# Layer 5's experts: each expert's rows scattered to its own region and worked through in 63 tiles of 128

**Profiler page.** The page is one execution under the profiler, slowest core; times in us unless marked ns, Lnnn a source line. Parts: engine busy times, 40 slices in busy tenths (PEclk is TensorE's granted clock), DMA queues, the critical chain, the costliest instruction groups (busy, mean ns, idle before and its releaser), DMA issues. The chain is left out here.

```text
span 1965.8 us, 30123 instructions
## 1 busy us (share of the span) xinstructions
PE 1820.6 (93%) x11144; PEld 1406.2 (72%) x11144; DVE 1246.5 (63%) x2606; ACT 1005.6 (51%) x2285; POOL 644.0 (33%) x764
## 2 busy tenths in 40 slices
PE   8998999899999798899999989877999988999997
PEld 6886677788888644688888855666888744555686
DVE  4544676577777846655444464786444667888876
ACT  3213787255555577433333423653333369888542
POOL 1204211233332401222222224443222344888522
PEclk9998898999999989999999999878999998999999
DMA  5003401201011100133333210010223101000011
GB/s 227 28 28 97 109 1 58 86 1 44 1 41 37 39 8 1 37 116 105 105 119 123 105 41 1 1 41 34 94 105 109 54 1 41 1 1 1 1 66 44
DMA packets 25622, 105.57 MB, mean 54 GB/s; under 512 B 3642, under 2 KB 9530, under 8 KB 21508
## 3 DMA queue, kind: packets, MB, share of 16 engines
q1 hardware_dynamic: 23316, 101.87, 15.2%
q0 software_dynamic: 1728, 1.58, 0.6%
q10 hardware_dynamic: 432, 0.20, 0.0%
HBM read 97.56 MB, written 6.07 MB: 53 GB/s over the span
## 5 line engine op out<-in xcount | busy, mean ns | idle before, releaser
L145 PE MATMUL ps<-R 128*128 128x512 f32 (+3 forms) x4944 | 871.4, 340 | 24.1 <-DVE R L151 10.5
L145 PEld LDWEIGHTS ps<-R 128*128 128x128 f32 (+1 forms) x4944 | 738.3, 192 | 142.6 <-issue 19.1
L151 POOL TENSOR_TENSOR R<-W,R 128x768 fp32r<-128x768 f32 (+2 forms) x106 | 182.1, 1723 | 565.4 <-ACT R L2363 421.2
L148 ACT ACTIVATE AR<-AR 128x128 f32<-128x128 f32 (+4 forms) x548 | 265.2, 556 | 124.3 <-DVE AR L162 94.0
L151 DVE TENSOR_TENSOR AR<-ps,AR 128x512 f32<-128x512 f32 (+5 forms) x266 | 137.6, 536 | 207.7 <-PE ps L145 179.3
L2391 ACT CAST R<-AR 128x512 fp32r<-128x512 f32 x148 | 91.7, 621 | 278.4 <-DVE AR L151 249.1
L145 PE MATMUL ps<-W,AR 128*128 128x256 f32 (+3 forms) x1184 | 201.0, 348 | 8.4 <-ACT AR L1554 7.9
L262 PEld LDWEIGHTS ps<-cf,AR 128*128 128x128 f32 (+5 forms) x904 | 115.2, 148 | 107.6 <-issue 48.2
L145 PEld LDWEIGHTS ps<-W,AR 128*128 128x128 f32 (+2 forms) x1184 | 152.3, 163 | 40.0 <-issue 18.6
L165 DVE TENSOR_TENSOR_SCAN AR<-AR,ps 128x512 f32<-128x512 f32 x128 | 154.1, 1216 | 33.3 <-PE ps L262 23.9
L262 PE MATMUL ps<-cf,AR 128*128 128x128 f32 (+5 forms) x904 | 152.6, 288 | 23.4 <-ACT AR L148 10.5
(11 more groups left out here) (206 smaller groups left out, 2159.5 us busy)
## 6 DMA issues: line engine op xcount, KB each, us to landing
W<-in_wts SPq DMA_DIRECT2D x14, 1920.0 KB, 8.3
AR<-shd SPq DMA_DIRECT2D x32, 512.0 KB, 3.5
W<-in_wts SPq DMA_DIRECT2D x4, 2048.0 KB, 8.5
AR<-shd SPq DMA_DIRECT2D x20, 384.0 KB, 3.4
W<-in_wts SPq DMA_DIRECT2D x5, 1280.0 KB, 7.5
AR<-shd SPq DMA_DIRECT2D x20, 256.0 KB, 4.0
W<-in_wts SPq DMA_DIRECT2D x2, 1536.0 KB, 8.5
AR<-shd SPq DMA_DIRECT2D x20, 128.0 KB, 3.8
```

The costliest lines, as they stand in the source:

```text
L145: return self.e.matmul(o, l, r, start=start, stop=stop, skip_group_check=True)
L148: return self.e.activation(o, i, f, bias=bias, scale=scale)
L151: return self.e.tensor_tensor(o, a, b, op)
```

**Timings so far.**

| | us |
|---|---|
| median of 3 runs | 1961.05 |
| the three runs | 1956.74, 1961.05, 1965.94 |
| span of the profiled execution | 1965.8 |
| run nearest to that span (taken as its own time) | 1965.94 |
| mean granted clock of PE, share of full | 0.958 |
| PE busy, of the span | 1820.6 (93%) |

**Computes.**

```python
def _L1_ffn_ref(hidden_states, gate_w, Wg, Wu, Wd, cWg, cWu, cWd):
    ...
    w, sel = _routing(x, gate_w)            # softmax over 32; the 4 largest, divided by their sum
    cw_large = jnp.zeros((T, NUM_EXPERTS), x.dtype).at[rows, sel].add(w)
    cw_small = jnp.zeros((T, NUM_CHUNK), x.dtype).at[rows, sel // GROUP].add(w)
    large = _moe(x, Wg, Wu, Wd, cw_large)   # sum over e of (silu(x Wg[e]) * (x Wu[e]) * cw[e]) Wd[e]
    small = _moe(x, cWg, cWu, cWd, cw_small)
    return (large + SMALL_SCALE * small).reshape(B, S, H)
```

**Change tried.** Layer 5 becomes `DispatchedExperts`. Each expert gets a region of 1024 rows in a DRAM tensor `xs`. A token's four rows are written into its experts' regions, the filled parts of the regions are cut in tiles of 128 rows, and 63 tiles are computed, the most that 4096 rows over 32 experts can fill. A tile's results go to the DRAM tensor `ys`, and each token gathers its four rows from there and sums them by its shares. In parts:

- In layer 4, for each block b of the state: logits and a rank on PE (`pe_logits`, `pe_rank`), the four experts and the rows on DVE (`dve_keep`, `dve_choose`, `dve_slots`), and four indirect transfers of 128 rows of 1 KB on POOL (`pool_scatter`). The rows of blocks 6 and 7 are scattered behind layer 4.
- `dve_table` makes a table with, for each tile, the offset of its large expert's weights, of its small expert's, and its first row.
- All weights of layer 5 lie in SBUF at once: `WL` over the slots of `W` and most of `AR0`, and `AR1`. SP and ACT load them while layers 3 and 4 run and just behind; SP also fills `xs` with zeros (32 transfers of 1 MB) during layer 3.
- A tile: SP reads its row from the table into a register and loads 128 rows; PE turns them (2 transposes); ACT copies; PE makes gate and value as plain float32 products (for each half of the 256 features 192 columns for the large expert and 256 for the small), with the weights' address from two registers that PE itself reads from the table; ACT takes the silu, DVE the product; PE turns it (2 transposes), DVE copies, PE goes down (2 products of 256 columns), ACT copies, SP stores.
- Behind the tiles POOL gathers four rows for each token of a block (4 indirect transfers for each block), DVE sums them in four steps; blocks 6 and 7 are gathered within layer 6, and blocks 4 to 7 summed there.

```diff
@@ layer 4
-                    if v == 33:
-                        e.wait_ge(*T.exped.at(64))
-                        for b in range(5):
-                            layers[5].pe_logits(e, b)
...
+                    if v % 4 == 2 and v >= 14:
+                        layers[5].pe_logits(e, (v - 14) // 4)
+                    if v % 4 == 2 and v >= 18:
+                        layers[5].pe_rank(e, (v - 18) // 4)
...
+                    if r == 4 and b >= 1:
+                        if b >= 2:
+                            layers[5].dve_slots(e, b - 2)
+                        layers[5].dve_keep(e, b - 1)
+                    if r == 6 and b >= 1:
+                        layers[5].dve_choose(e, b - 1)
+                layers[5].dve_slots(e, 6)
+                layers[5].dve_keep(e, 7)
...
+                    if b >= 5:
+                        layers[5].pool_scatter(e, b - 5)
                     if b >= 3:
                         pool_rstd(e, l, b - 3)
@@ layer 5
+            def sp_load(self, e, i):
+                e.wait_ge(*self.T.xupright.at(i - 2))
+                r = nc.values_load(self.tab[i:i + 1, 2:3], engines=[mybir.EngineType.SP], min_val=0, max_val=31 * REGION + 896,
...
+                e.e.dma_start(self.xg[i % 3], xs[bass.ds(r, 128), :]).then_inc(s_xg[i % 3], 16)
...
+                e.wait_ge(s_scat, 16 * 32)
+                e.wait_ge(*T.tabled.at(1))
+                for i in range(3):
+                    self.sp_load(e, i)
+                for s in range(-1, TILES + 2):
+                    if s + 4 < TILES:
+                        self.sp_load(e, s + 4)
+                    if s >= 2:
+                        self.sp_store(e, s - 2)
+                e.wait_ge(*T.down.at(TILES))
...
+            def pe_gate(self, e, i, at):
+                T, x, o = self.T, self.xt[i % 2], self.gates(i)
+                e.wait_ge(*T.xcopied.at(i + 1))
+                e.wait_ge(*T.prod.at(i - 1))
+                for c in range(2):
+                    e.mm(o[:, :, 0:96], x[:, tok(c)], WL[:, bass.ds(at[0] + 192 * c, 192)], c == 0, False)
+                    t = e.mm(o[:, :, 96:224], x[:, tok(c)], AR1[:, bass.ds(at[1] + 256 * c, 256)], False, c == 1)
+                t.then_inc(T.gate.sem, 1)
...
+                self.pe_rank(e, 7)
+                self.pe_totals(e)
+                e.wait_ge(s_large, 16 + 64)
+                e.wait_ge(*T.tabled.at(1))
+                at = {0: self.pe_offsets(0)}
+                self.pe_turn_x(e, 0)
+                for s in range(TILES + 2):
+                    if s == 19:
+                        e.wait_ge(s_late, 32 + 16)
+                    if s < TILES:
+                        self.pe_gate(e, s, at[s])
+                    if s + 1 < TILES:
+                        at[s + 1] = self.pe_offsets(s + 1)
+                    if 1 <= s <= TILES:
+                        self.pe_turn_a(e, s - 1)
+                    if s + 1 < TILES:
+                        self.pe_turn_x(e, s + 1)
+                    if s >= 2:
+                        self.pe_down(e, s - 2, at.pop(s - 2))
...
+            def dve_combine(self, e, b):
...
+                for j in range(4):
+                    t = e.st3(y, G[:, j, :], self.share[:, b, j:j + 1], y if j else X[:, b, :], ALU.mult, ALU.add)
...
+            def pool(self, e):
+                self.pool_scatter(e, 6)
+                self.pool_scatter(e, 7)
+                for b in range(6):
+                    self.pool_gather(e, b)
+                    if 1 <= b < 5:
+                        pool_rstd(e, self.l, b - 1)
@@ layer 6
-                                if m == 0:
-                                    five.pe_last(e)
...
-                                    five.dve_sum(e, m + 4)
+                                    five.dve_combine(e, m + 4)
...
                                 for b in (4 + t, 5 + t):
                                     pool_rstd(e, 5, b)
+                                    if t == 0:
+                                        five.pool_gather(e, b + 2)
```

More of the change, by code:

```diff
@@ L44 @@
 NSEL = 24 + 32 + 25
+RF = {}
+RFN = 0
+for _n, _w in (("thr", 8), ("place", 1), ("row", 1), ("large", 32), ("small", 32), ("region", 32)):
+    RF[_n] = (RFN, RFN + _w)
+    RFN += _w
+RB = {}
+RBN = 0
+for _n, _w in (("tri", 128), ("ones", 128), ("region", 32)):
+    RB[_n] = (RBN, RBN + _w)
+    RBN += _w
+TILES = 63
+REGION = 1024
+LW, SW = 640, 768
 def bits(a):
@@ L91, in constants @@
             sel[32 * part + np.minimum((128 * i + f) // 176, 16), 56 + i, f] = 1.0
-    return cf, bits(cb), al.reshape(128, 4096), bits(sel.reshape(128, NSEL * 128))
+    rf = np.zeros((128, RFN), np.float32)
+    rb = np.zeros((128, RBN), np.float32)
+    ex = np.arange(32)
+    for n, v in (("thr", np.maximum(128.0 * np.arange(8), 0.5) - 1.0 * (np.arange(8) == 0)), ("large", LW * ex),
+                 ("small", SW * (ex // 2)), ("region", REGION * ex)):
+        rf[:, RF[n][0]:RF[n][1]] = v[None, :]
+    rf[:, RF["place"][0]] = p
+    rf[:, RF["row"][0]] = 128 * p
+    rb[:, RB["tri"][0]:RB["tri"][1]] = p[:, None] <= p[None, :]
+    rb[:, RB["ones"][0]:RB["ones"][1]] = 1.0
+    rb[0, RB["region"][0]:RB["region"][1]] = REGION * ex
+    return cf, bits(cb), al.reshape(128, 4096), bits(sel.reshape(128, NSEL * 128)), rf, bits(rb)
 WIN = (((1, 0, 32, 0), (0, 0, 32, 32)),
@@ L188, in build @@
         half = sb("half", [128, 8])
+        with nc.sbuf_tensor("WL", [128, 32 * LW], F32) as WL:
+            pass
         W = sb("W", [128, 3, SLOTW])
@@ L228, in stage @@
             for name, n in counts.items():
[L229 to L232, removed]
+                s = SHARED.get(name, name)
+                if s not in sems:
+                    sems[s], sent[s] = sem("s_" + name), 0
+                made[name] = Signal(sems[s], sent[s])
+                sent[s] += n
             return namedtuple("Stage", made)(**made)
@@ L241, in build @@
         s_sh, s_table = [sem(f"s_sh{i}") for i in range(3)], sem("s_table")
+        s_rf, s_zero, s_large, s_late, s_scat = s_c, s_al, s_n, s_y, sem("s_scat")
+        s_xg, s_yg, s_got = s_sh, s_b, [sem(f"s_got{i}") for i in range(4)]
+        xs = nc.dram_tensor("xs", (32 * REGION, 256), F32).ap()
+        ys = nc.dram_tensor("ys", (128 * TILES, 256), F32).ap()
         sq = nc.dram_tensor("sq", (2, 2, 16, 8, 3, 512), F32).ap()
@@ L2597, in pe @@
             def pe(self, e):
-                T, l, five = self.T, self.l, layers[5]
+                T, l = self.T, self.l
                 e.wait_ge(*loaded(first_chunk[l]))
```

435 lines of the change are left out of this document (344 added, 91 removed).

**Forecast.** Layer 5 was taken as bound by PE alone. The terms, +6 +8 in layer 4, +18 in, 239 for 341, +5 +29 out, sum to -35 us: 1926 against the runs' median, range 1870 to 2000.

**Outcome.** Change in run time: -2.5%.

The changed kernel takes 1913.81 us (median of 4 runs, 1901.31 to 1918.38) against 1962.59 beside it: a ratio of 0.9745, 95% interval 0.9708 to 0.9782. The forecast was 1926, 35 us less than before; measured were 48.8. The sum is right in its sign, and for the reason that it gave: the dense steps are gone from PE, and the tiles in their place take less. That its size came out near is luck in part: one term was 56 us too long, and others together 42 too short.

What follows compares the result with a forecast made beforehand.

Steps and rivals of the forecast that it cites:

- A tile: Layer 5's tile on PE: 3.0 us of array work plus 0.8 exposed register work, 3.8 us; 63 are 239.4.
- PE's list is never far ahead: Tile loop: PE stops before each gate for ACT's copy, so gate products hide only one of two register loads.
- register loads open: Rival, tile loop: both loads and the computations are paid, a tile is 4.9 us, the time 1995; chance 0.20.
- the clock: Rival, tile loop: clock falls to 0.66, 4.55 us in place of 3.0, +97 us, time 2023; chance 0.08.
- Indirect transfers: POOL's 64 scatters and gathers: 1.2 us each, twice the nearest row, bounds 0.586 and 2.3.
- POOL at its upper bound: Rival, POOL's indirect transfers: 2.3 us each in the pauses and layer 4's end, 1966, no change; chance 0.13.
- both prices low: Rival, tiles and POOL: exposed register work 0.2 us, indirect transfer 0.59, -38 and -23, time 1865; chance 0.14.
- Layer 4: Routing woven into layer 4: 6 us more in its middle, 8 at its end where scatters delay norms.
- just fit: Layer 4's middle, POOL: four scatters (4.8), slots (0.7) and factor (0.8) fit in 6.9 us before the norm.
- Into the tiles: From layer 4's complete state to the first gate product: logits, eight scatters, landing and row loads, 18 us.
- Out of the tiles: Last tile to layer 6: 5 us to results landed, then 29 of gathers and norms, POOL setting the pace.
- section on transfers: Zeros in layer 3 and layer 5's weights are free; the last 4.2 MB have until tile 19.

Runs made afterwards that it cites:

- routing behind: Changed kernel with all of layer 5's routing and all 32 scatters moved out of layer 4's loop to stand behind it; 1922.59 us, ratio 0.9788.
- the best version: Changed kernel with layer 8's weights later, norm factor before scatters, DVE's routing at r = 5 and 7, layer 6 gathers before two norm factors; 1875.68 us, 0.9552.
- fixed offsets: Changed kernel without PE's two register loads a tile, weights taken from a fixed expert by tile number (layer 5's outputs wrong); 1905.80 us, ratio 0.9714.
- The edit to POOL's order there: Gathers of blocks 6 and 7 put ahead of blocks 4 and 5's norm factors in layer 6; run on the changed kernel with two other edits, 1887.08 us.
- norm first: Changed kernel with a block's norm factor ahead of the four scatters in POOL's list in layer 4; 1895.73 us, ratio 0.9662.
- busy pause: Changed kernel with eight unread products of 512 columns on PE in the pause ahead of the first tile; 1911.31 us, ratio 0.9715.

**Why the prediction came out right, point by point.**

**A tile.** Forecast 3.8, bounds 3.0 to 5.7; measured 2.82, below the lower bound. This is the step that was most mis-sized. The exposed 0.8 is 0. The prices were near (a load 0.307 and not 0.45, a computation 0.046 and not 0.06); what failed is the overlap. The argument that PE's list is never far ahead, because of the wait for ACT's copy, was wrong: the way down covers that wait, from the fourth tile on the loop shows none, and taking loads and computations away changed nothing. In the array's 3.0 the transposes were too high, 0.16 for 0.11 (0.43 for four in the loop); the pass of 192 columns is 0.165 and was right. The 0.16 misread: the 0.32 us from two transposes to the next product are not all work, the weight loads (PEld) stand idle in them:

```profile
606.07 0.52 PEld L145 LDWEIGHTS ps<-AR 64*128 64x128 f32 x8 [0.17 <-issue]
```

From the first gate to the last way down the forecast had 241.9 (239.4 and 2.5); measured were 186.3: 56 us less. The Trainium skill ("DMA: Bandwidth & Descriptors", Latency and other measured facts) has a floor of about 600 ns for a register load; here it is 307 on PE and 272 on SP, and the measurement decides. The rival *register loads open* is refuted.

**The clock.** In the loop it is 1.00 from 870.70 on and PE does not wait, so the rival *the clock* did not come true, and the rule cited for it is not put to the test here. The pauses on both sides ran at 0.50 to 0.55; PE has only 2.25 and 2.77 us of work in them, so what the lower clock cost is mainly the slow first tiles, some 4 us against the traces with one slow tile (189.38 and 185.4).

**Indirect transfers.** Forecast 1.2 us each; measured from start to start 1.27 for a scatter (842.85 to 844.12) and 1.25 for a gather (1051.10 to 1052.35), of which 0.95 to 0.97 busy. Right; *POOL at its upper bound* falls with it, and *both prices low* with this half (its other half, little exposed, came true).

**Layer 4.** Forecast 6 for the middle (bounds 0 to 16) and 8 for the end (1.5 to 15); measured 5 x 3.27 = 16.4 and 19.78 - 8.75 = 11.0. The end was right in mechanism and place: 8.3 of it is the order of scatters and norm factor. The middle was mis-sized beyond its bound, because the bound was DVE's own added time, 2.0 a block, and a block grew by 3.27. Of this the runs give 0.6 to 0.8 to POOL's order, so the step by which four scatters "just fit" there was wrong too, and 1.75 to the place of DVE's work between two maxima; 0.7 (14.84 - 14.16) is left to the rest of what is woven in. What the lower clock has in these shares is not shown.

**Into the tiles.** Forecast 18, measured 857.88 - 838.81 = 19.1. Right. But the last 4.2 MB of weights, which the forecast called free, are asked for just when the state is complete, and SP asks for the first rows only 854.64 - 851.38 = 3.3 us behind the end of the last scatter:

```profile
838.45 0.39 ACTq L2813 DMA_DIRECT2D WL<-in_gl  x1
...
854.64 17.14 SPq L2510 DMA_DIRECT2D Y<-xs  x7
```

In routing behind, where these weights were asked for 51 us ahead of that end, it is 2.1 us (862.09 to 864.22). So a collision as in the way out may cost about 1 us here, in the best version too (3.6 us there); no run moved these weights alone.

**Out of the tiles.** Forecast 2.6 from the last tile and 29 from the first gather to layer 6; measured 1047.26 - 1044.2 = 3.1 and 36.9. Without layer 8's weights in flight it is 31.0. The step that said that POOL sets the pace was right but for this: it counted the gathers' issue and not that SP's next weights start at the same moment. The forecast's section on transfers looked only at those ahead of the tiles.

**The sum to layer 6's start.** Forecast -35, measured -69.7. From one to the other: layer 4's first block came 1.7 earlier in this execution, layer 4 cost 13.4 more than forecast, the way in 1.1 more, the tiles 55.6 less, the way out 8.4 more: -35 - 1.7 + 13.4 + 1.1 - 55.6 + 8.4 = -69.4.

**Behind it**, 20.4 us were given back, and the prediction, which had 0 with a bound of +8 for layer 6's half and nothing after, saw only the first part of it. (1) By the last copied block of layer 5 it is -61.8: 7.9 went to the last gathers and sums. The edit to POOL's order there gave 1.3 of them; where the rest went stays open. (2) By the end of layer 6, -55.5. Its stretch is 133.1 us at clock 0.88:

```profile
1112.00:1245.10 133.10, 119.33 (x547) 82.28 (x557) 79.71 (x163) 66.81 (x204) 57.97 (x60) 0.88 0.00 1
```

Before, it was 126.8 at 0.92; with fixed offsets 126.5 at 0.94, with the norm first 119.6 at 0.99, in the busy pause 133.9 at 0.88. The code of this stretch is the same in all of them and its length goes with the granted clock, so this part belongs to the execution and not to the change, as far as these traces show; what set the clock there stays open. (3) 2.2 more are lost by the end of layer 10 (-53.3); this I did not follow up. (4) 4.0 at the very end, last section.

So the forecast came out within 14 us by luck: a loop that was 56 us too long in it stood against costs around and behind the loop that were 42 too short (13.4 + 1.1 + 8.4 - 1.7 + 20.4).

**What to carry to other kernels.**

Before a sequencer's own work is priced, ask whether the engine behind it is ever idle: here 0.9 us of register loads and address arithmetic in each tile of 2.82 cost nothing, because the array had work queued. Work woven into a ring of engines is not priced by its own length (here 2.0 us of DVE's work, with what else was woven in, made a block 3.27 longer); put it behind the second of two operations that another engine waits for, and put a short operation on the critical path ahead of long ones in a shared list. And when a pause ends on transfers, list every transfer that the same moment releases: those that are wanted later can wait.

**What the runs showed of the hardware that was not expected.**

The program with indirect transfers on POOL ends later. Behind the last norm the span of before runs on for 2.1 us (1963.71 to 1965.8), that of the changed kernel for 6.1 (1910.45 to 1916.5). The instructions that close the program on POOL, changed kernel and then before:

```profile
L4205 POOLq DRAIN  x1: 6912/6912/6912, 1909.4 to 1909.4; - x1
```

```profile
L3836 POOLq DRAIN  x1: 1682/1682/1682, 1962.7 to 1962.7; - x1
```

6.91 us against 1.68, and 6.91 in all thirteen kernels with scatters and gathers. No run took the indirect transfers away alone, so that they are the cause is argued and not shown.
